# The A matrices fetched by SP's plain DMAs at a row number in a register, instead of GpSimd's row gathers

### Which function is being tuned?

```python
# B=64 sequences, N=32 rows, H=512, F=1376, RANK=16, 16 adapters; f32
def lora_add(base, inp, A, B):
    Ab = A[layer_idx][lora_indices]      # per sequence: (RANK, in)
    Bb = B[layer_idx][lora_indices]      # per sequence: (out, RANK)
    t = einsum('bri,bni->bnr', Ab, inp)
    return base + einsum('bor,bnr->bno', Bb, t) * 0.5
gate = lora_add(einsum('bnh,fh->bnf', x, W_gate), x, A_gate, B_gate)
up   = lora_add(einsum('bnh,fh->bnf', x, W_up),   x, A_up,   B_up)
act  = silu(gate) * up
down = lora_add(einsum('bnf,hf->bnh', act, W_down), act, A_down, B_down)
x = x + down
x = x + einsum('bct,bcd->bdt', x, weights[condition])   # 32x32 per sequence
```

### What was edited?

GpSimd keeps the gathers of B, of the mix weights and of the A blocks of pair 0. All other A blocks come by plain DMAs: SP loads the block's first row number from `rows` into a register (`value_load`) and issues a DMA of 128 consecutive rows, four per tile. In stage one they stand in SP's list ahead of the pair's spills, in stage two ahead of `load_actT` of the same tile.

```diff
@@ -153,6 +153,7 @@
         x_first_landed = sem("x_first_landed")
         xT_landed = by_tile("xT_landed")
         a_landed = by_tile("a_landed")
+        a_first_landed = by_tile("a_first_landed")
         b_landed = by_tile("b_landed")
         spilled = [sem(f"spilled{s}") for s in range(NS)]
         actT_landed = by_tile("actT_landed")
@@ -345,11 +346,19 @@
                         .then_inc(spilled[s], 16)
 
             def pair(pr, first=False, last=False):
+                if first:
+                    sp.wait_ge(rows_ready, 1)
                 if not last:
                     load_xT(pr + 1, 0)
                     load_xT(pr + 1, 1)
                 if not first:
                     spill(pr - 1, 2)
+                if not last:
+                    load_a(pr + 1, 0)
+                    load_a(pr + 1, 1)
+                else:
+                    load_a_dn(0)
+                    load_a_dn(1)
                 for s in range(2):
                     if last and s == 0:
                         load_down()
@@ -373,6 +382,23 @@
                     actT_dram[bass.ds(m, 1), (NC - 1) * P:F, :].rearrange("o p n -> p (o n)"))\
                     .then_inc(actT_landed[e], 16)
 
+            def first_row(tile, col):
+
+                return sp.value_load(rows[0:1, tile, col:col + 1], min_val=0, max_val=(ADAPTERS - 1) * P)
+
+            def load_a(pr, t):
+                reached(sp, a_ready[t], pr)
+                for q in range(TILE_SEQS):
+                    sp.dma_start(a_raw[t][:, q, :], a_gu_rows[bass.ds(first_row(2 * pr + t, q), P), :])\
+                        .then_inc(a_landed[t], 16)
+
+            def load_a_dn(m):
+                reached(sp, a_dn_ready, m - 1)
+                for q in range(TILE_SEQS):
+                    sp.dma_start(a_dn_raw[m % 2][:, q, :],
+                                 a_dn_rows[bass.ds(first_row(m, TILE_SEQS + 1 + q), P), :])\
+                        .then_inc(a_dn_landed[m % 2], 16)
+
             def load_x(m, e):
                 reached(sp, out_ready, m - 1)
                 sp.dma_start(x_sb[e][:, :], x[bass.ds(m * P, P), :]).then_inc(x_landed[e], 16)
@@ -398,14 +424,18 @@
             load_x(0, 0)
             load_x(1, 1)
             spill(PAIRS - 1, 2)
+            load_a_dn(2)
             load_actT(2, 0)
+            load_a_dn(3)
             load_actT(3, 1)
             store(0, 0)
             load_x(2, 0)
             for j in range(1, TILES // 2 - 1):
+                load_a_dn(2 * j + 2)
                 load_actT(2 * j + 2, 0)
                 store(2 * j - 1, 1)
                 load_x(2 * j + 1, 1)
+                load_a_dn(2 * j + 3)
                 load_actT(2 * j + 3, 1)
                 store(2 * j, 0)
                 load_x(2 * j + 2, 0)
@@ -425,50 +455,22 @@
                 return pool.indirect_dma_start(
                     dst, None, src, bass.IndirectOffsetOnAxis(ap=rows[:, tile, col:col + 1], axis=0))
 
-            def gather_a(pr, t, q0=0, q1=TILE_SEQS):
-                reached(pool, a_ready[t], pr)
-                for q in range(q0, q1):
-                    gather(a_raw[t][:, q, :], a_gu_rows, 2 * pr + t, q).then_inc(a_landed[t], 16)
+            def gather_first_a(t):
+                for q in range(TILE_SEQS):
+                    gather(a_raw[t][:, q, :], a_gu_rows, t, q).then_inc(a_first_landed[t], 16)
 
             def gather_b(pr, s, t):
                 n = SECTIONS[s][1]
                 reached(pool, b_ready[t], NS * pr + s)
                 gather(b_raw[t][:, 0:2 * n], b_gu_rows[s], 2 * pr + t, TILE_SEQS).then_inc(b_landed[t], 16)
 
-            def gather_a_dn(m, q0=0, q1=TILE_SEQS):
-                reached(pool, a_dn_ready, m - 1)
-                for q in range(q0, q1):
-                    gather(a_dn_raw[m % 2][:, q, :], a_dn_rows, m, TILE_SEQS + 1 + q).then_inc(a_dn_landed[m % 2], 16)
-
-            def two_of_a(pr, t, half):
-
-                q0, q1 = 2 * half, 2 * half + 2
-                if pr < PAIRS:
-                    gather_a(pr, t, q0, q1)
-                else:
-                    gather_a_dn(t, q0, q1)
-
-            def first_pair():
-                gather_b(0, 1, 0)
-                gather_a(1, 0)
-                gather_b(0, 1, 1)
-                gather_a(1, 1)
-                for t in range(2):
-                    gather_b(0, 2, t)
-                for t in range(2):
-                    gather_b(1, 0, t)
-                    two_of_a(2, 0, t)
-
             def pair(pr):
-                for t in range(2):
-                    gather_b(pr, 1, t)
-                    two_of_a(pr + 1, 1, t)
-                for t in range(2):
-                    gather_b(pr, 2, t)
+                for s in range(1, NS):
+                    for t in range(2):
+                        gather_b(pr, s, t)
                 if pr + 1 < PAIRS:
                     for t in range(2):
                         gather_b(pr + 1, 0, t)
-                        two_of_a(pr + 2, 0, t)
 
             def gather_b_dn(m):
                 reached(pool, b_dn_ready, m - 1)
@@ -479,18 +481,16 @@
                 gather(mix_raw[m % 2][:, :], mix_rows, m, 2 * TILE_SEQS + 2).then_inc(mix_landed[m % 2], 16)
 
             pool.wait_ge(rows_ready, 1)
-            gather_a(0, 0)
+            gather_first_a(0)
             gather_b(0, 0, 0)
-            gather_a(0, 1)
+            gather_first_a(1)
             gather_b(0, 0, 1)
-            first_pair()
-            for pr in range(1, PAIRS):
+            for pr in range(PAIRS):
                 pair(pr)
             gather_mix(0)
             pool.wait_ge(s_used, FAST)
             gather_b_dn(0)
             for m in range(2, TILES):
-                gather_a_dn(m)
                 gather_b_dn(m - 1)
                 gather_mix(m - 1)
             gather_b_dn(TILES - 1)
@@ -508,7 +508,10 @@
                 hi(xT_hi[t][:, :], xT_raw[t][:, :]).then_inc(xT_hi_ready[t], 1)
 
             def split_a(pr, t):
-                sc.wait_ge(a_landed[t], 16 * TILE_SEQS * (pr + 1))
+                if pr == 0:
+                    sc.wait_ge(a_first_landed[t], 16 * TILE_SEQS)
+                else:
+                    sc.wait_ge(a_landed[t], 16 * TILE_SEQS * pr)
                 reached(sc, t_done[t], pr)
                 hi(a_part("hi", t), a_raw[t][:, :, :].rearrange("p q (k c) -> p q k c", k=KH))\
                     .then_inc(a_hi_ready[t], 1)
```

### What did one profiled run look like?

The page is one execution under the profiler, slowest core; times in us unless marked ns, Lnnn a source line. Parts: engine busy times, 40 slices in busy tenths (PEclk is TensorE's granted clock), DMA queues, the critical chain, the costliest instruction groups (busy, mean ns, idle before and its releaser), DMA issues.

```text
span 456.0 us, 6952 instructions
## 1 busy us (share of the span) xinstructions
PE 438.8 (96%) x2465; PEld 394.2 (86%) x2465; DVE 337.1 (74%) x621; ACT 212.2 (47%) x396; POOL 223.1 (49%) x212
## 2 busy tenths in 40 slices
PE   4999999977999999999999999899999999999997
PEld 4978988856898898888888888798999999999996
DVE  5779798776885876875975876986766676676665
ACT  6665334447246245344444444825434545433441
POOL 3774752251353453451551561577776566666210
PEclk9999999997999999999999999999999999999999
DMA  8957663363367466465575569977766667656621
GB/s 269 381 183 183 209 162 104 76 203 97 108 195 194 98 185 183 120 203 142 133 207 126 141 190 368 234 185 220 206 181 193 192 202 211 177 175 174 170 87 46
DMA packets 93426, 81.11 MB, mean 178 GB/s; under 512 B 50928, under 2 KB 75888, under 8 KB 93392
## 3 DMA queue, kind: packets, MB, share of 16 engines
q1 hardware_dynamic: 80304, 43.60, 33.5%
q0 software_dynamic: 12800, 36.98, 28.2%
q10 hardware_dynamic: 288, 0.10, 0.1%
HBM read 65.18 MB, written 15.47 MB: 177 GB/s over the span
## 4 chain that ended last, share of the span: by engine, by line
PE 83%; DVE 8%; DMA 3%; ACT 2%; issue 2%; POOL 1%; SPq 0%; DVEq 0%; ACTq 0%
PE bank L1278 27%; PE bank L1174 8%; PE bank L1175 8%; PE bank L1176 8%; PE bank L1129 7%; PE bank L1130 6%; PE bank L1131 6%; PE bank L1196 3%; PE bank L1197 3%; DMA b_raw<-in_b_rows,rows 3%; PE bank L1308 2%; PE bank L1288 2%; DVE wd L758 2%; DVE b_gu L762 1%; POOL a_raw L425 1%
## 5 line engine op out<-in xcount | busy, mean ns | idle before, releaser
L1278 PE MATMUL bank<-wd,actT_hi 128*128 128x288 f32 x660 | 114.2, 295 | 2.1 <-DVE actT_lo L758 1.6
L425 POOL DMA_INDIRECT b_raw<-in_b_rows,rows x48 | 48.8, 1016 | 127.3 <-DVE b_gu L762 123.6
L1278 PEld LDWEIGHTS bank<-wd,actT_hi 128*128 128x128 f32 x660 | 97.3, 188 | 4.1 <-issue 2.9
L425 POOL DMA_INDIRECT a_raw<-in_a_gu_rows,rows x64 | 66.0, 1032 | 25.6 <-issue 19.2
L425 POOL DMA_INDIRECT a_dn_raw<-in_a_dn_rows,rows x64 | 68.3, 1068 | 19.5 <-issue 19.5
L762 DVE SCALAR_TENSOR_TENSOR b_gu<-b_raw,low_rows,b_gu 128x1024 fp32r<-128x1024 f32 (+1 forms) x48 | 56.0, 1166 | 23.7 <-ACT b_gu L503 23.7
L1278 PE MATMUL bank<-wd,actT_lo 128*128 128x288 f32 (+1 forms) x330 | 70.7, 296 | 0.0
L503 ACT ACTIVATE b_gu<-b_raw 128x1024 fp32r<-128x1024 f32 (+1 forms) x48 | 46.3, 964 | 16.1 <-DMA b_raw<-in_b_rows,rows 14.9
L1278 PEld LDWEIGHTS bank<-wd,actT_lo 128*128 128x128 f32 (+1 forms) x330 | 52.9, 188 | 0.0
L585 ACT ACTIVATE act<-bank 128x512 f32<-128x512 f32 (+1 forms) x48 | 26.1, 547 | 42.2 <-PE bank L1197 42.2
L758 DVE TENSOR_TENSOR actT_lo<-actT_raw,actT_hi 128x1280 fp32r<-128x1280 f32 (+1 forms) x32 | 27.0, 885 | 14.8 <-ACT actT_hi L503 13.9
(11 more groups left out here) (173 smaller groups left out, 1000.5 us busy)
## 6 DMA issues: line engine op xcount, KB each, us to landing
actT_raw<-actT_dram SPq DMA_DIRECT2D x16, 640.0 KB
actT_dram<-staging SPq DMA_DIRECT2D x64, 128.0 KB, 2.8
x_sb<-in_x SPq DMA_DIRECT2D x16, 256.0 KB, 3.9
xT_raw<-in_xT SPq DMA_DIRECT2D x15, 256.0 KB, 2.9
out<-out_sb SPq DMA_DIRECT2D x15, 256.0 KB, 2.1
actT_dram<-staging SPq DMA_DIRECT2D x32, 88.0 KB, 3.6
wd_raw<-in_w_down SPq DMA_DIRECT2D x10, 256.0 KB, 8.1
gu_landing<-in_w_gate SPq DMA_DIRECT2D x8, 256.0 KB, 6.1
```

What stands on the lines that cost most here:

```text
L425: return pool.indirect_dma_start(dst, None, src, bass.IndirectOffsetOnAxis(ap=rows[:, tile, col:col + 1], axis=0))
L1278: last = pe.matmul(ps_down[e][half][:, 0:HALF], a[e][0:n, c, :], wd[0:n, c, part, at:at + HALF], start=(c == 0 and i == 0), stop=(c == NC ...
```

### How long did it take before?

| | |
|---|---|
| median of 3 runs | 457.28 us (456.5 to 458.76) |
| the profiled execution's own time | 457.84 us |
| its span in the profile | 456.0 us |
| TensorE matmul (PE) busy | 438.8 us (96%) |
| VectorE (DVE) busy | 337.1 us (74%) |
| ScalarE (ACT) busy | 212.2 us (47%) |
| GpSimd (POOL) busy | 223.1 us (49%) |
| mean granted TensorE clock | 0.992 |

### Faster or slower?

New time over old: 1.0135, so slower.

| | before | after |
|---|---|---|
| median, 10 runs each | 457.74 us | 463.77 us (463.19 to 465.65) |
| ratio | 1 | 1.0135, 95% interval 1.0117 to 1.0154 |
| the profiled execution's own time / its span | 457.84 / 456.0 us | 464.83 / 463.0 us |
| TensorE busy | 438.8 us | 439.6 us |
| GpSimd busy | 223.1 us | 96.5 us |

The change costs 6.0 us by the medians. The profiled execution of after lies 1.1 us above its median, so the trace has 7.0 us to account for.

The account below looks back on a forecast made before the run. The prediction took TensorE to bound the kernel, busy for 96% of the span. Its sum was 457.3 + 3.2 (SP's issues) + 0.8 (queue) - 0.5 (GpSimd freed) = 460.8 us, range 456.5 to 465.5 us.

Parts of the forecast that it names:

- TensorE bounds the kernel, and only its few waits count.: Whole kernel: TensorE is busy for 96% of the span, so a change counts only where it alters one of its waits.
- Freeing GpSimd brings 0.5 us.: Stage one, TensorE's 3.6 us wait ended by ScalarE: without A gathers in GpSimd's queue it shortens by 0.5 us.
- In the pairs of stage one a few microseconds more are covered.: Stage one's pairs, like stage two's steady part: a few microseconds more work in SP's list are covered.
- TensorE waits for the low half of tile 2's actT, 1.6 us in two waits, and is already waiting there.: Start of stage two: TensorE waits 1.6 us in two waits, the longest 1.4, so added delay passes through.
- Four blocks in front of actT of tile 2 cost 3.2 us, and 0.8 more for the queue.: Start of stage two: four DMAs with register loads delay actT 2.1 to 4.3 us, middle 3.2; 352 KB queued adds 0.8.
- actT passes the delay on to TensorE.: Start of stage two, tile 2: TensorE already waits for actT's low half, so the 3.2 and 0.8 us reach it.
- the way to the other side: SP does the four loads while standing behind its queue anyway; actT lands as before, B fetches slightly quicker: 456.8 us.

### Why the prediction had the direction and little more than half the size

The prediction added 3.5 us; 6.0 were measured. The main cause of the 6.0 us is SP's time. Each of the 120 A blocks costs SP about 1.1 us in a list that runs in order, and in two places what stands behind them is soon due. With the blocks of tiles 0 and 1 of stage two moved one pair earlier, and those of tile 2 ahead of the last spill, the kernel took 457.9 us, a ratio of 0.9989 (0.9973 to 1.0004) to before: the whole loss is in the place of these twelve blocks. With A still gathered by GpSimd and only register loads put into SP's list, two for each block, it took 464.45 us: SP's time alone is enough to make a loss of this size, without A's bytes in its queue. That these bytes have a share of the first wait is not excluded: in that kernel the first actT was with ScalarE 8.33 us after its issue, in the change 9.73.

- **"TensorE bounds the kernel, and only its few waits count."** Held. Its busy time went from 438.8 to 439.6 us; the 7.0 us of the spans are waits and slow clock.
- **"Freeing GpSimd brings 0.5 us."** No sign of it. The wait in stage one that this was to shorten went from 3.58 to 3.76 us, and with the twelve blocks moved the time was that of before; the interval of that run would still hold a gain of 0.5 us. GpSimd had been waiting for VectorE in 123.6 of its 127.3 idle us in front of the B gathers, so taking gathers from it had little to shorten.
- **"In the pairs of stage one a few microseconds more are covered."** This is the step that failed. It holds for seven of the eight pairs. In the last, the list goes on to w_down and the first actT, and the trace of before showed that nothing held SP there: the spills ended at 267.32 us and w_down was issued from 267.37 on. Eight blocks at 1.1 us put it to 275.90. TensorE's wait for tile 0 went from 1.39 to 5.49 us, and behind it the granted clock was 0.72 over 288 to 300 us (1.00 before), which cost 1.9 us more. With only this place left as in the change, the kernel took 461.14 us, a loss of 3.0 us by the ratio and 3.5 by the medians, for which the sum had no term.
- **"TensorE waits for the low half of tile 2's actT, 1.6 us in two waits, and is already waiting there."** This was a row read at the wrong place. Of the two waits, 1.39 us stands at the start of tile 0 (292.03 us) and 0.25 at that of tile 1; at tile 2 TensorE waited 0.43 us. The longest wait for an actT thus marked the place that the sum left out.
- **"Four blocks in front of actT of tile 2 cost 3.2 us, and 0.8 more for the queue."** The place was right, and the total came near partly by luck: with only this place left as in the change the loss is 4.4 us by the ratio and 5.1 by the medians. The parts were not right. The four blocks took 4.6 us more of SP (4.80 against 0.17 us between spill and actT), beyond the upper bound of 4.3. A DMA by itself was sized rightly: 0.53 us were assumed, and with the row numbers fixed in the program, so without register loads, it was 0.51 from one to the next; the register load with its arithmetic took 0.58, above the range of zero to 0.53. The 0.8 us for the queue do not show: from its issue until ScalarE had it, actT of tile 2 took 5.27 us (310.36 to 315.63) and before 6.68 (301.92 to 308.60). With only this place left TensorE's wait was 3.77 us, and the lower clock behind it, which the sum did not have, came on top (a granted clock of 0.87 from 312 to 325 us). The Trainium skill, page "DMA: Bandwidth & Descriptors", section "Latency and other measured facts", puts the floor of a `tensor_load` near 600 ns. Here that instruction alone took 0.27 us, less than the floor; with its arithmetic and bounds check it was 0.58 us.
- **"actT passes the delay on to TensorE."** It was the A block of the same tile that did. ScalarE stood at it for 3.00 us with the `h_hi` that TensorE's mix needed next in its order, and TensorE waited 2.29 us for `h_lo`. The prediction followed one transfer and did not ask who reads the blocks that were themselves moved.
- **"SP's loads hide behind its queue" (the way to the other side).** Fell: w_down and actT of tile 2 moved by the full time of the blocks, and behind 16 register loads alone w_down started 9.46 us after the spill. The Trainium skill says on the same page, section "Anatomy of one DMA — SWDGE (gpsimd) path", that a DMA's semaphore wait is done by the issuing sequencer before dispatch and not by the DMA engines. The traces agree: in the kernel before SP's queue stood still for 178.3 us, in 23 waits, until VectorE had made the `staging` that a spill reads.

### What carries over to other kernels?

An engine that only issues DMAs has a timetable too. Before work is added to its list, it pays to go through the list for the places where it issues one thing right after another with no wait between, and to look at when what stands behind is due; idle time elsewhere in the list doesn't help there. Here twelve blocks out of 120 made the whole loss, and moving them to where the queue only waits took it away. Taking work from an engine whose waits another engine ended gave nothing back that was measured. And a wait that is read as a sum has to be looked up in time before a delay is added to it: the one of 1.4 us stood at tile 0 and not at tile 2.

### What did the runs show of the hardware that was not expected?

- A DMA from SP with its row number in a register cost SP 1.09 to 1.12 us, of which the DMA's issue was 0.34 to 0.36 and the load (0.27), its arithmetic (0.15), the bounds check and the gaps the rest; two register loads cost 1.18 (2 x 0.59, the mean of 16). A row gather took GpSimd 1.03 to 1.07 us with 0.30 between two of them.
- With the row numbers fixed in the program SP's issues of A blocks ran at 0.51 us each in the steady part of stage two, and at 0.65 in front of w_down.
- A wait of TensorE costs more than its length when the clock falls behind it: after 5.49 us of idle time the products ran at the lower level for about 4 us and lost 1.9; with the blocks of tiles 0 and 1 one pair earlier the granted clock was 0.87 over 13 us behind a wait of 3.77; after the 2.29 us wait of the change it stayed at 1.00. The length of the wait alone does not settle it: with the change and row numbers fixed in the program the clock fell behind 2.59 us (0.87 from 312 to 325 us), and with only register loads put into the kernel before it did not fall behind 2.58 (1.00 over the same stretch). Behind the wait on ScalarE near 105 us, 3.58 us before and 3.76 after, it was 0.72 and 0.86 from 100 to 112 us.
